# A macaron transformer block on one core: setup and first FFN as one stage, and a bisection by two bits a step

## The diff under test

Setup and first feed-forward become one block. All of x is loaded once into a tile `xa` and stays there; the halves of the normalised tiles lie in `y`, where the product of a tile later overwrites them. The weights are loaded into parts of `y` that are still free, their largest values are taken between tiles, router and expert weights are split between the first tiles on ScalarE and GpSimd, and those of the attention are loaded a second time in ten pieces and split during the bisection. GpSimd normalises, with the root taken for four tiles at a time. Ten expert products run between the tiles of the norms, the others in the choice. The bisection decides two bits a step: three thresholds are tried, two counted on VectorE and the third on ScalarE by signs, and counts are 16-bit operands of TensorE. A step of the end checks the threshold once more. The loops of this block are written out. x1 is stored in eight groups, and the attention's queue waits for these stores instead of the end of the block.

```diff
-TOP_BIT = 29
+TOP_BIT = 28
...
+            PRE, PER, ITER = 10, 8, TOP_BIT // 2 + 1
+            READY = 7
...
+            def counted(self, i):
+                return self.PRE + i * self.PER + 2
+
+            def decided(self, i):
+                return self.PRE + (i + 1) * self.PER
 
...
-                with dve.Fori(0, self.ITER // 5) as turn:
-                    for k in range(5):
-                        at, i = turn * (5 * self.PER), turn * 5
-                        dve.tensor_scalar(self.junk[:, :], self.gates[:, :], tried.bitcast(F32), None, ALU.is_ge, ALU.add,
-                                          accum_out=self.cnt[:, 0:1]).then_inc(self.v, 1)
-                        dve.tensor_scalar(bit, bit, 1, None, ALU.logical_shift_right).then_inc(self.v, 1)
-                        dve.wait_ge(self.v, at + (pre + k * self.PER + 2))
-                        dve.scalar_tensor_tensor(out=with_next, in0=bit, scalar=1, in1=tried,
-                                                 op0=ALU.logical_shift_right, op1=ALU.bitwise_or).then_inc(self.v, 1)
-                        dve.wait_ge(self.t, i + (k + 2))
-                        dve.tensor_scalar(few, self.bank(1)[:, 0:1], float(CAP), -1.0, ALU.is_lt, ALU.mult)\
-                           .then_inc(self.v, 1)
-                        dve.wait_ge(self.v, at + (pre + k * self.PER + 4))
-
-                        dve.scalar_tensor_tensor(out=tried, in0=few, scalar=bit, in1=with_next,
-                                                 op0=ALU.bitwise_and, op1=ALU.bitwise_xor).then_inc(self.v, 1)
-                        dve.wait_ge(self.v, at + (pre + k * self.PER + 5))
...
+                for i in range(self.ITER):
+                    for k in range(2):
+                        dve.tensor_scalar((self.junk[:, :], self.rank)[k], self.gates[:, :],
+                                          self.tried[:, k:k + 1].bitcast(F32), None, ALU.is_ge, ALU.add,
+                                          accum_out=self.cnt[:, k:k + 1]).then_inc(self.v, 1)
+                    dve.tensor_tensor(self.turned[:, :], self.tried[:, :], self.step[:, :], ALU.bitwise_xor)\
+                       .then_inc(self.v, 1)
+                    dve.tensor_scalar(self.step[:, :], self.step[:, :], 2, None, ALU.logical_shift_right)\
+                       .then_inc(self.v, 1)
+                    dve.tensor_scalar(self.worth[:, :], self.worth[:, :], 0.25, None, ALU.mult).then_inc(self.v, 1)
+                    base[0] += 5
+                    dve.wait_ge(self.v, base[0])
+                    dve.wait_ge(self.t, i + 2)
+                    link(dve.scalar_tensor_tensor(out=self.took[:, :], in0=self.bank(1)[:, 0:3], scalar=float(CAP),
+                                                  in1=self.worth[:, :], op0=ALU.is_ge, op1=ALU.mult))
+                    link(dve.tensor_scalar(self.turned[:, :], self.turned[:, :], self.took[:, 0:1], self.took[:, 1:2],
+                                           ALU.bitwise_xor, ALU.bitwise_xor))
+                    link(dve.tensor_scalar(self.tried[:, :], self.turned[:, :], self.took[:, 2:3], None,
+                                           ALU.bitwise_xor))
...
+            def scalar(self, ac, between=lambda i: None):
+
                 ac.wait_ge(self.v, 3)
                 ac.activation(self.z[:, :, :], self.z[:, :, :], ACT.Exp).then_inc(self.a, 1)
+                between(-1)
+                for i in range(self.ITER):
+                    ac.wait_ge(self.v, self.decided(i - 1))
+                    with nc.allow_low_precision("whole numbers up to 512 are exact"):
+                        ac.activation(self.signs, self.gates[:, :], ACT.Sign, bias=self.tried[:, 2:3].bitcast(F32),
+                                      scale=-1.0, accum_out=self.cnt[:, 2:3]).then_inc(self.a, 1)
+                    between(i)
 
...
+                pe.wait_ge(self.ready, self.READY)
+                for i in range(self.ITER):
+                    if i > 0:
+                        pe.wait_ge(self.v, self.decided(i - 1))
+                    pe.matmul(self.bank(1)[:, 0:3], self.same, self.above[:, :], start=True, stop=True)
+                    pe.wait_ge(self.v, self.counted(i))
+                    pe.matmul(self.bank(1)[:, 0:2], self.same, self.cnt[:, 0:2], start=False, stop=True,
+                              skip_group_check=True)
+                    pe.wait_ge(self.a, i + 2)
+                    pe.matmul(self.bank(1)[:, 2:3], self.minus, self.cnt[:, 2:3], start=False, stop=True,
+                              skip_group_check=True).then_inc(self.t, 1)
+                    fill(i)
...
+            E_AT, Q_AT, O_AT, B_AT, M_AT = 9, 13, 24, 28, 31
+            raw_e = spare(E_AT, 4).rearrange("p (k n) -> p k n", k=KT)
+            raw_q = spare(Q_AT, 11).rearrange("p (k n) -> p k n", k=KT)
+            raw_o = spare(O_AT, 4).rearrange("p (k n) -> p k n", k=KT)
+            eb_s = spare(B_AT, 1)[0:1, :]
...
+            def piece(i):
+
+                slot = slots[:, (i % 2) * 2 * E:(i % 2) * 2 * E + 2 * E]
+                if i < 2 * KT:
+                    k, cols = i // 2, slice((i % 2) * HALF, (i % 2 + 1) * HALF)
+                    return (wq_t[:, k, cols], slot[:, 0:HALF], wqkv_h[:, k, cols], wqkv_l[:, k, cols],
+                            up[:, SC_Q:SC_Q + 1])
+                k = slice((i - 2 * KT) * 2, (i - 2 * KT) * 2 + 2)
+                return (wo_t[:, k, :], slot.rearrange("p (k n) -> p k n", k=2), wo_h[:, k, :], wo_l[:, k, :], wsc[:, 0:1])
+
+            LAG = 6
+            EARLY = 10
+            FIRST = 11
...
+                sp.dma_start(xa[:, 0, :], rows_of(0, 1)[:, 0, :]).then_inc(x_in[0], 16)
+                sp.dma_start(cst[:, :], consts[:, 0:C_MASK]).then_inc(cst_in, 16)
+                for u in range(1, 4):
+                    sp.dma_start(xa[:, u, :], rows_of(u, 1)[:, 0, :]).then_inc(x_in[u], 16)
+                sp.dma_start(raw_r[:, :, :], wr.rearrange("(k p) n -> p k n", p=P)).then_inc(wr_in, 16)
+                sp.dma_start(raw_e, we.rearrange("(k p) n -> p k n", p=P)).then_inc(we_in, 16)
+
+                def load(g):
+                    sp.dma_start(xa[:, 4 * g:4 * g + 4, :], rows_of(4 * g, 4)).then_inc(xg_in[g - 1], 16)
+
+                load(1)
+                sp.dma_start(mask_f, consts[:, C_MASK:C_LOW]).then_inc(mask_in, 16)
+                sp.dma_start(eb_s, eb).then_inc(eb_in, 16)
+                sp.dma_start(rms_s[:, :], rms).then_inc(rms_in, 16)
+                sp.dma_start(rb_s[:, :], rb.broadcast_to([P, NX])).then_inc(rb_in, 16)
+                sp.dma_start(lam_in[:, :, :], lams.rearrange("a (h d) -> h a d", h=H)).then_inc(lams_in, 16)
+                load(2)
+                sp.dma_start(raw_q, wq_t).then_inc(wq_in, 16)
+                sp.dma_start(raw_o, wo_t).then_inc(wo_in, 16)
+                for g in range(3, NT // 4):
+                    load(g)
+                sp.wait_ge(rows_done, 6)
+                for i in range(3):
+                    sp.dma_start(bias_b[i:i + 1, :], brow[:, i, :]).then_inc(rows_in, 16)
+
+                sp.wait_ge(xt_done, NT)
+                for i in range(PIECES):
+                    if i >= 2:
+                        sp.wait_ge(piece_lo, i - 1)
+                    source, raw, _, _, _ = piece(i)
+                    sp.dma_start(raw, source).then_inc(piece_in[i % 2], 16)
+
+                for g in range(NT // 4):
+                    sp.wait_ge(x1_done, 4 * g + 4)
+                    sp.dma_start(x1_d[g // (TB // 4)].rearrange("(t p) e -> p t e", p=P), xa[:, 4 * g:4 * g + 4, :])\
+                      .then_inc(x1_st[g], 16)
...
+                extra = {4: [biggest_first], 6: [scales_first], 9: [biggest_q(0)], 10: [biggest_q(1)],
+                         11: [casts, biggest_q(2)], 12: [biggest_q(3)], 13: [biggest_o], 16: [scales_second],
+                         15: [lam_sums], 22: [lam_diag], 27: [lam_rows]}
+                for s in range(NT + LAG):
+                    if s < NT:
+                        stats(s)
+                    for f in extra.get(s, ()):
+                        f()
+                    if s >= LAG:
+                        low(s - LAG)
+                    if s < NT:
+                        mean(s)
+
...
+                for u in range(NT):
+                    dve.wait_ge(y_out, u + 1)
+                    dve.scalar_tensor_tensor(out=xa[:, u, :], in0=y[:, u, :], scalar=cw[:, u:u + 1], in1=xa[:, u, :],
+                                             op0=ALU.mult, op1=ALU.add).then_inc(x1_done, 1)
...
+                def normalise(u):
+                    g, k = u // 4, u % 4
+                    if u >= 4:
+                        gp.wait_ge(xt_done, u - 3)
+                    gp.tensor_scalar(xn[:, k, :], xa[:, u, :], nm[:, g % 2, k:k + 1], rstd[:, g % 2, k:k + 1],
+                                     ALU.add, ALU.mult).then_inc(xn_done, 1)
+
...
```

(184 more changed lines are left out.)

382 lines of the change are left out of this document (236 added, 146 removed).

## What the kernel has to compute

```python
def _L0_ffn_ref(x, router_w, router_b, expert_w, expert_b):
    NUM_EXPERTS, C = 16, 1.0
    bs = b * s
    k = min(int(bs * C / NUM_EXPERTS), bs)
    xf = x.reshape(bs, h)
    S = jax.nn.softmax(xf @ router_w + router_b, axis=-1)
    G, idx = jax.lax.top_k(S.T, k)
    out = jnp.einsum('ekh,hd->ekd', xf[idx], expert_w) + expert_b
    weighted = G[..., None] * out
    y = jnp.zeros((bs, h), dtype=x.dtype).at[idx.reshape(-1)].add(weighted.reshape(-1, h))
...
x = x + 0.5 * _L0_ffn_ref(_layernorm(x, axis=-1), ...)
x = x + _L0_attn_ref(_layernorm(x, axis=-1), ...)
x = x + 0.5 * _L0_ffn_ref(_layernorm(x, axis=-1), ...)
```

## Baseline

| what | us |
|---|---|
| time, median of 3 runs (2120.3 to 2132.3) | 2126.25 |
| time of the profiled execution | 2123.43 |
| span of the profiled execution | 2121.7 |
| PE / DVE / ACT / POOL busy | 1555.5 / 1467.3 / 1219.2 / 1057.3 |
| setup: first load of x for the norms issued at | 64.35 |
| norms: first at 67.09, logits copied at | 145.75 |
| first choice: steps of the bisection | 154.15 to 243.5 |
| first choice: row weights ready, adds begin at | 252.27 |
| last add at 299.23, first load of the attention at | 303.16 |
| last stage: begins at | 2019.80 |
| last stage: first step at 2027.41, row weights ready at | 2095.39 |
| last stage: adds end at | 2116.99 |

### Its profile

The page is one execution under the profiler, slowest core; times in us unless marked ns, Lnnn a source line. Parts: engine busy times, 40 slices in busy tenths (PEclk is TensorE's granted clock), DMA queues, the critical chain, the costliest instruction groups (busy, mean ns, idle before and its releaser), DMA issues. The chain is left out here.

```text
span 2121.7 us, 44318 instructions
## 1 busy us (share of the span) xinstructions
PE 1555.5 (73%) x10713; PEld 1091.9 (51%) x10713; DVE 1467.3 (69%) x4351; ACT 1219.2 (57%) x3332; POOL 1057.3 (50%) x1477
## 2 busy tenths in 40 slices
PE   0579814347888888988888888888888888886521
PEld 0355402125666666666666666666666566763221
DVE  5774431127887888888888888888888776751167
ACT  0121102126887878887888887788878776761100
POOL 0220003225666667767766777767677565552200
PEclk9999956666878999899999999999999877676655
DMA  3330271111111111111111121111111100000084
GB/s 122 94 87 0 67 245 30 41 39 33 24 28 36 41 48 43 38 51 47 45 48 38 43 52 43 49 43 38 49 48 42 40 20 20 15 15 30 35 324 158
DMA packets 183784, 122.58 MB, mean 58 GB/s; under 512 B 140225, under 2 KB 140609, under 8 KB 183746
## 3 DMA queue, kind: packets, MB, share of 16 engines
q1 hardware_dynamic: 183746, 122.15, 19.6%
HBM read 57.07 MB, written 33.55 MB: 43 GB/s over the span
## 5 line engine op out<-in xcount | busy, mean ns | idle before, releaser
L1185 ACT ACTIVATE ex<-bank,nbias 128x512 f32<-128x512 f32 (+3 forms) x1024 | 527.8, 534 | 141.2 <-DVE nbias L902 140.7
L895 DVE TENSOR_REDUCE nmax<-bank 128x2 f32<-128x1024 f32 (+3 forms) x448 | 340.7, 795 | 29.9 <-PE bank L1331 29.5
L1361 PEld LDWEIGHTS bank<-vs,pr 128*128 128x128 f32 x2560 | 343.2, 210 | 17.8 <-issue 13.4
L1361 PE MATMUL bank<-vs,pr 128*128 (+1 forms) x2560 | 343.4, 286 | 7.2 <-issue 4.1
L1329 PE MATMUL bank<-ks,qs 96*128 (+2 forms) x1024 | 271.8, 342 | 95.7 <-ACT ex L1185 94.2
L1343 PE MATMUL bank<-cst,df 128*128 128x128 f32 x1280 | 274.5, 319 | 88.8 <-ACT pr L1202 88.5
L1081 POOL TENSOR_SCALAR ex<-ex,gam 128x128 f32<-128x128 f32 (+3 forms) x512 | 313.4, 623 | 0.0
L1202 ACT ACTIVATE pr<-bank 128x128 f32<-128x128 f32 (+3 forms) x512 | 233.0, 455 | 70.5 <-PE bank L1343 70.1
L927 DVE CUSTOM_DVE_ANT_0 df<-ex 128x128 f32<-128x128 f32 (+3 forms) x512 | 263.3, 529 | 9.7 <-issue 4.9
L1343 PEld LDWEIGHTS bank<-cst,df 128*128 128x128 f32 x1280 | 174.1, 171 | 117.9 <-ACT pr L1202 101.6
L1185 ACT ACTIVATION_READ_ACCUMULATOR ex<-bank,nbias 128x1 f32 x1024 | 216.6, 212 | 0.0
(11 more groups left out here) (215 smaller groups left out, 3164.0 us busy)
## 6 DMA issues: line engine op xcount, KB each, us to landing
qs<-turned SPq DMA_DIRECT2D x384, 64.0 KB, 2.2
xs<-in_x SPq DMA_DIRECT2D x64, 256.0 KB, 3.0
x_dram<-y SPq DMA_DIRECT2D x32, 256.0 KB, 3.8
b_xs<-x_dram SPq DMA_DIRECT2D x32, 256.0 KB, 2.6
x<-x_dram SPq DMA_DIRECT2D x32, 256.0 KB, 2.7
x_dram<-x SPq DMA_DIRECT2D x32, 256.0 KB, 2.0
y_dram<-scratch SPq DMA_DIRECT2D x32, 256.0 KB, 2.0
c_x<-x_dram SPq DMA_DIRECT2D x8, 1024.0 KB, 13.6
```

Source lines behind the costliest of these rows:

```text
L895: ins = dve.tensor_reduce(nmax[:, j, i, :], energy(j, i), X, ALU.max, negate=True)
L1185: ac.activation(ex[j % 4][:, a, lo:hi], energy(j, i)[:, a, :], ACT.Exp, bias=nbias[:, j, i, a:a + 1], scale=reg, accum_out=esum[:, j, i, a ...
L1361: mm = pe.matmul(bank[:, 7, t * DV:(t + 1) * DV], pr[j % 2][:, lo + k * P:lo + (k + 1) * P], val, start=(k == 0), stop=(k == t))
```

## On the chip

The kernel now needs 5.6% less time.

The changed kernel took 2013.05 us (median of 4 runs, 1997.61 to 2016.94) against 2129.28 us of the kernel before on the same chip: a ratio of 0.9436, 95% interval 0.9401 to 0.9472. The profiled execution took 2014.64 us with a span of 2012.9 us, so the two spans differ by 108.8 us.

| us | before | after | two bits alone | two bits, x kept | no maximum | no early products |
|---|---|---|---|---|---|---|
| first statistics of x | 67.09 | 3.62 | 68.33 | 67.28 | 3.47 | 3.54 |
| first choice begins | 146.48 | 111.62 | 148.06 | 145.83 | 95.49 | 98.91 |
| adds begin | 252.27 | 181.67 | 213.07 | 211.34 | 165.05 | 168.31 |
| last add ends | 299.98 | 202.96 | 262.65 | 246.01 | 186.34 | 204.67 |
| attention's first load issued | 303.16 | 204.53 | 265.82 | 251.30 | 187.91 | 206.24 |

A forecast was written before the change was run, and what follows sets the result against it. Bounds taken: VectorE in setup and norms, TensorE in the first bisection, the second read of x in the adds. 2126 less 100 (earlier attention) less 10 (last stage) gave about 2016 us, between 1992 and 2042; faster 0.97.

The forecast's parts named there:

- the 100 us: Before the attention: merged setup, shorter choice and x on chip start it near 203 us instead of 303, 100 us less.
- The norms end near 102 us: First stage: 12 us start, 11 tiles of 2.1 us, then 21 of 1.8 and 10 experts of 2.8; 146 before.
- The first choice takes 75 us: First bisection: 15 steps instead of 30 at 3.4 us, 51 us, about 75 with head and tail, instead of 106.
- The feared opposite: First bisection steps over 8 us, norms at the old pace, attention on a slower TensorE clock: 2140 us; slower given 0.02.
- The adds take 24 us instead of 50: End of first stage: with x on chip, 32 adds of 752 ns are 24 us instead of 50.
- The last stage is 10 us shorter: Last stage's bisection: 15 steps of about 2.95 us, 44 instead of 58, less 4 for longer tail and head.
- The attention keeps its length: Attention between first and last stage: the sum gives it no term of its own; stores fall behind its first tile.

The follow-up runs named there:

- two bits alone: Kernel before with only the new two-bit bisection, in first and last stage; all 32 expert products still to be made at the choice: 2069.87 us, ratio 0.976.
- two bits, x kept: Kernel before with the new bisection and x loaded once and kept on chip; setup stays in front, VectorE normalises: 2050.75 us, ratio 0.9653.
- no maximum: Changed kernel with both GpSimd maxima over partitions replaced by copies, so the output is not the reference's: 1989.47 us, ratio 0.9368.
- no early products: Changed kernel with EARLY = 0 for 10, so no expert product runs among the norms: 2001.2 us, ratio 0.9428.

## Looking back

### Why the prediction was right

The prediction gave 2016 us (1992 to 2042); 2013.05 us was measured. Its two largest changes, an earlier attention and a shorter last stage, are the ones that came, but the closeness is in part luck: inside the first, the norms ended 10 us late and other terms were too long by almost as much, and the last stage's gain was put at half of what it was.

**The main cause: the attention starts 98.6 us earlier, at 204.5 us instead of 303.2.** The prediction gave 100 us. Put on in steps, it divides so. With only the two-bit bisection the attention began at 265.8 us, 37.3 us earlier. With x kept on chip as well, it began at 251.3, 14.5 us more. With the setup laid among the norms, the normalising on GpSimd, the weights of the attention split beside the bisection and x1 stored behind the stage, but no early products, it began at 206.2, 45.1 us more. This is the largest share, since the first tile's statistics start at 3.5 us instead of 67.3, of which slower norms give 17 us back; its parts were not tried one by one. With ten products among the norms, as the change has it, it began at 204.5, 1.7 us more. Counted by parts of the change over the whole kernel, the bisection by two bits is worth the most: 37.3 us here and 19.6 us in the last stage, with a median of 2069.87 us against 2126.0.

The terms behind the 100 us (102 for the norms, 75 for the choice, 24 for the adds) add up to 201 us, and the prediction wrote about 203. The norms came 9.6 us late, the choice was 4.9 us and the adds 1.1 us shorter, and 2 us were rounding: that these nearly cancel is luck.

**The norms end near 102 us: missed, they ended at 111.6 us.** The start of the tiles was right (12 us assumed; the first transposes ran at 11.0 us). The first 11 tiles were to take 2.1 us each and be done at 35 us; the twelfth was transposed at 53.9 us. What the prediction put between tiles without a price held them up. The maximum over partitions on GpSimd has a record of 0.37 us; with it replaced by a copy the twelfth tile was transposed at 45.7 us, and the norms ended at 95.5 us, so the first of the two reductions cost 8.2 us and both cost 16.1. The rest is not parted by a run, but up to 55 us VectorE spent some 14 us on the largest values of the weights, and from 36 to 52 us it was busy for 15.9 of 16 us. From the twelfth tile on the error went the other way: 66 us were forecast, 38 for 21 tiles and 28 for ten products, and it took 57.7 us with the second reduction in it. Without the ten products the norms ended 12.7 us earlier, at 98.9 us, so a product cost 1.3 us there and not 2.8.

**The first choice takes 75 us: it took 70.1 us.** The step was right, 3.4 us forecast and 3.34 us measured (121.23 to 171.32 us, 15 steps); its head and tail, 20 us together, were shorter than the 24 that the forecast leaves for them. The feared opposite, that weight pieces, products and counts wait for each other until a step takes over 8 us, did not come: from 140 to 160 us VectorE, ScalarE and TensorE were each busy for 17.5 to 18.0 us of 20. What the prediction did not say is why the choice shrinks: in the kernel before TensorE was full in its steps (20.00 of 20 us) with one product in each, 30 of the 32. With the new bisection 20 stand in the choice, and in the changed kernel the other ten of these stand among the norms.

**The adds take 24 us instead of 50: 22.9 us to the attention's first load, instead of 50.9.** This was priced rightly, 32 adds of 752 ns against 747 ns measured. But the term is not the price of keeping x alone. With 12 products still to be made behind the choice, keeping x brought only 14.5 us, as the adds then waited 12.8 us for TensorE.

**The last stage is 10 us shorter: undersized, it was 19.8 us shorter in the profile** (and 19.6 to 19.9 us in each kernel with the new bisection). A step was taken as 2.95 us and measured 2.60 us; the old one was taken as 1.9 us and measured 1.98 us. So the steps cost 39.0 us instead of 59.3, where 44 instead of 58 had been forecast. The longer head and tail cost 0.5 us, not 4. From the end of the counting to the operation that reads TensorE's sum 0.69 us passed before and 0.37 us after. In that time TensorE's records are two matmuls of 362 ns each on 32-bit counts before, and one of 186 and one of 166 ns on 16-bit counts after. No run has 16-bit counts with one bit a step, so their share in the gain stays open.

**The attention keeps its length: not contradicted.** It took 9.6 us more in the pair of profiles, but in six profiles with the same code for it, but for the order of its first transfers in the changed kernel, it took from 1702.8 to 1726.4 us, so this difference is no effect that can be laid to the change. The missed 10 us of the last stage and these 10 us cancelled in the profiled execution, which is luck too; in the medians the fall was 116 us, where 110 had been forecast.

### What to carry to other kernels

A preparation that needs none of the main data should stand among the tiles, but ask of each of its instructions what it holds up: a reduction on GpSimd with a record of 0.37 us cost the norms about 8 us each of the two times here. Before pricing a resource that is freed (a read, a wait), ask what would hold the same place next: keeping x on chip was worth 14.5 us, as the products left over then held the adds, and moving ten of these among the norms cost there what it freed here. Where a loop pays a round trip between engines in each step, deciding two bits a step halves the round trips: with as many counts on VectorE as before, and the third threshold of each step counted on ScalarE beside them, the last stage's loop fell from 59.3 to 39.0 us, though counting is the larger part of a step. Where other work stands in the steps, as one product in each did in the first stage, ask where that work goes when there are fewer steps: with the new bisection alone a step took 2.87 us and not 2.98, ten more products, some 28 us of TensorE, stood behind the loop, and they were hidden only as long as the adds waited for x.

### What was not expected of the hardware

A GpSimd reduction over partitions with a record of 0.37 us had 6.2 us of silent time before it and 7.1 us behind it where no data was waited for, and the first call showed 3.7 and 4.7 us of it; a row's mean tells nothing of it, the idle time marked "issue" does. With the two reductions replaced by copies the norms ended 16.1 us earlier. In the kernel before, where GpSimd had stood idle, the same reduction began within 0.2 us of its input, and only the instruction behind it came late, 3.6 us after its own.

The same attention code varied by 24 us between profiles, from 1702.8 to 1726.4 us. TensorE's busy time in it goes from 1353.8 us in the shortest to 1381.5 in the longest, while that of VectorE stays at 1213.7 to 1216.8 us. Its granted clock over the whole attention is 0.85 in the shortest and 0.84 in the five others, so the clock goes with the length only roughly. Stretches of the changed kernel (1726.3 us from the attention's first load to the last stage) and of the one without early products (1702.8 us), each 200 us behind that first load (1.00 is the level of 2.4 GHz and 0.50 that of 1.2 GHz, so a clock between them is a mean over both):

```profile
404.00:504.00 100.00, 85.88 (x558) 65.34 (x559) 74.29 (x238) 76.41 (x222) 59.67 (x94) 0.78 0.14 32
```

```profile
406.00:506.00 100.00, 88.22 (x601) 67.56 (x600) 78.60 (x251) 79.62 (x234) 61.79 (x96) 0.82 0.16 35
```

At a clock of 0.82 TensorE got through 601 matmuls where at 0.78 it did 558; a part of that may be a different point in the same work. TensorE had been full of products just before the attention in the second kernel and idle during the adds in the first (180 to 200 us: 19.89 and 8.37 of 20 us), but the kernel with x kept, where it was full too, had a long attention (1726.4 us). What decides it stays open.
